# A recommendation tower on one core: ten one-hot tables in place of seven, a narrow gram per sample, and pairs packed through memory

**Trace summary.** How to read it: one execution, slowest core, us unless ns; L and a number is a source line. 1 busy time by engine, 2 the same in 40 slices (tenths; PEclk the granted TensorE clock), 3 DMA queues, 4 the chain that set the end, 5 groups by cost and what they waited for, 6 DMA issues and landing times.

```text
span 440.1 us, 8240 instructions
## 1 busy us (share of the span) xinstructions
PE 375.5 (85%) x3028; PEld 359.7 (82%) x3028; DVE 224.2 (51%) x239; ACT 264.1 (60%) x492; POOL 287.7 (65%) x307
## 2 busy tenths in 40 slices
PE   1862088998999989997999899997999799988997
PEld 1751087898999989996999789997999699988876
DVE  5776412680567136732585166804673158568700
ACT  2111567757676776577467758575675747674812
POOL 5777327777777777777777777777777777770000
PEclk9998589999999999999999999999999999999999
DMA  5457302222222222222222222222222222224000
GB/s 127 158 169 220 122 14 56 66 70 67 61 63 72 62 56 68 72 59 56 66 70 65 54 64 60 76 54 61 62 72 58 55 65 70 64 56 174 0 1 1
DMA packets 23389, 31.75 MB, mean 72 GB/s; under 512 B 9514, under 2 KB 16037, under 8 KB 23370
## 3 DMA queue, kind: packets, MB, share of 16 engines
q0 software_dynamic: 9600, 19.68, 17.1%
q1 hardware_dynamic: 11786, 9.98, 8.0%
q10 hardware_dynamic: 1984, 1.84, 1.3%
HBM read 28.94 MB, written 0.01 MB: 66 GB/s over the span
## 4 chain that ended last, share of the span: by engine, by line
POOL 53%; issue 18%; PE 13%; DMA 11%; DVE 2%; ACT 2%; SPq 0%
POOL emb L373 53%; DMA gram<-in_tbl_dram 11%; PE ps_g L414 3%; PE ps_m L486 3%; DVE emb L627 2%; PE ps_g L457 2%; PE ps_t L430 1%; PE ps_m L462 1%; PE ps_m L464 1%; PE ps_m L463 1%; PE ps_t L512 1%; DMA emb<-in_tbl_dram,ids_all 1%; ACT featT L721 0%; ACT w_high L713 0%; ACT h L787 0%
## 5 line engine op out<-in xcount | busy, mean ns | idle before, releaser
L373 POOL DMA_INDIRECT emb<-in_tbl_dram,ids_all x300 | 286.9, 956 | 107.3 <-issue 90.8
L612 DVE TENSOR_TENSOR onehot<-ps_m,row_id 128x2048 fp32r<-128x2048 f32 x58 | 130.8, 2286 | 41.9 <-PE ps_m L391 41.1
L751 ACT ACTIVATE gram<-ps_g 26x208 f32<-26x208 f32 x224 | 118.0, 527 | 27.8 <-PE ps_g L457 20.1
L457 PE MATMUL ps_g<-featT 128*128 128x104 f32 x1024 | 126.6, 277 | 8.1 <-ACT gram L751 3.0
L457 PEld LDWEIGHTS ps_g<-featT 128*128 128x128 f32 x1024 | 118.5, 192 | 14.0 <-ACT gram L751 8.0
L414 PE MATMUL ps_g<-onehot,table_high 125*128 125x256 f32 x448 | 113.8, 293 | 6.2 <-DVE table_low L684 5.1
L414 PE MATMUL ps_g<-onehot,table_low 125*128 125x256 f32 x448 | 109.1, 282 | 0.0
L414 PEld LDWEIGHTS ps_g<-onehot,table_high 125*128 125x128 f32 x448 | 85.2, 190 | 8.0 <-issue 6.3
L414 PEld LDWEIGHTS ps_g<-onehot,table_low 125*128 125x128 f32 x448 | 85.1, 190 | 0.0
L430 PE MATMUL ps_t<-ident,emb 128*128 128x128 f32 x300 | 46.2, 278 | 35.7 <-ACT featT L729 18.1
L430 PEld LDWEIGHTS ps_t<-ident,emb 128*128 128x128 f32 x300 | 33.4, 142 | 38.3 <-ACT featT L729 18.2
(11 more groups left out here) (50 smaller groups left out, 336.8 us busy)
## 6 DMA issues: line engine op xcount, KB each, us to landing
emb<-in_tbl_dram,ids_all POOLq DMA_INDIRECT x300
gram<-in_tbl_dram SPq DMA_DIRECT2D x9, 500.0 KB
w_quads<-in_w_blocks_dram ACTq DMA_DIRECT2D x1, 1792.0 KB, 7.6
gram<-in_W_top_dram SPq DMA_DIRECT2D x3, 512.0 KB, 21.6
x<-in_dense_t_dram SPq DMA_DIRECT2D x8, 128.0 KB
x<-gram SPq DMA_DIRECT2D x15, 9.0 KB
x<-gram SPq DMA_DIRECT2D x15, 8.0 KB
x<-gram SPq DMA_DIRECT2D x15, 7.0 KB
```

The lines of the kernel that those rows point to most:

```text
L373: pool.indirect_dma_start(out=emb[:, b, f, :], out_offset=None, in_=tables[GATHERED_TABLES[f]][:, :], in_offset=bass.IndirectOffsetOnAxis( ...
L457: last = nc.tensor.matmul(ps_g[n % 2][:, k, 0:PACK * PAIR_G], featT[:, b, s:s + PACK, :], featT[:, b, s:s + PACK, 1:FEATURES], start=True, ...
L612: nc.vector.tensor_tensor(onehot[:, i % ONEHOT_BUFS, :, :], ps_m[i % 2][:, 0:GCOLS].unsqueeze(1).to_broadcast([128, OH_ROWS, GCOLS]), row_ ...
L751: last = nc.scalar.activation(cols[:, s, :, :], ps_g[n % 2][s * ROWS:s * ROWS + PAIR_G, :, s * PAIR_G:(s + 1) * PAIR_G], ACT.Copy)
```

**Timings so far.**

- time, median of 3 runs: 444.04 us (443.21 to 446.24)
- profiled execution, own time: 442.51 us
- profiled execution, span: 440.1 us
- mean granted TensorE clock: 0.981
- TensorE busy (matmuls): 375.5 us, 85%
- VectorE busy: 224.2 us, 51%
- ScalarE busy: 264.1 us, 60%
- GpSimd busy: 287.7 us, 65%
- chain of waits, largest shares: GpSimd 53%, issue 18%, TensorE 13%, DMA 11%

**Task.**

```python
e = jnp.stack([tbl_0[ids[:, 0]], ..., tbl_25[ids[:, 25]]], axis=1)
combined = jnp.concatenate([dense[:, None, :], e], axis=1)          # (2048, 27, 128)
interactions = jnp.einsum('bfd,bgd->bfg', combined, combined)
iu, ju = jnp.triu_indices(27, k=1)
h = jnp.concatenate([interactions[:, iu, ju], dense], axis=1)       # (2048, 351 + 128)
h = jnp.maximum(h @ W_top1 + b_top1, 0.0)                           # 512
h = jnp.maximum(h @ W_top2 + b_top2, 0.0)                           # 256
y = h @ W_top3                                                      # (2048, 1)
```

**Patch.** All ten tables of 1000 rows are looked up by one-hot matmuls, in every group; 16 are gathered. The ids of these tables come in by a layout of their own, one row per table, and one matmul of 256 columns spreads them. The gram of one sample is a matmul of 27 by 27; four samples write to the four quarters of the partitions. One ScalarE copy takes out 64 samples of a tile. The gram of a whole group goes to a scratch tensor in device memory by four DMAs, and three DMAs read it back as 3 x 126 rows of pairs (14 successive columns for each feature, taken cyclically). All copies of transposes are on ScalarE. The last group takes the same way as the others. Several tensors share their room (a table and its low part, for instance). The order of TensorE's program is new. The loops over groups are unrolled.

```diff
-N_ONEHOT = 7
-N_EXTRA = 2
+ONEHOT_TABLES = [f for f in range(N_TABLES) if TABLE_ROWS[f] == SMALL]
+N_ONEHOT = len(ONEHOT_TABLES)
...
 ONEHOT_BUFS = 3
+EARLY = 4
+QUADS = TILE // PACK
+HALVES = 2
+HALF = QUADS // HALVES
+GRAM_K = SLOTS * QUADS
+WIDTH = 14
+PAIR_F = 9
+PAIR_FROM = [0, 9, 17]
...
+            def dump_gram(q):
+                sp.wait_ge(gram_copied, SLOTS * HALVES * (q + 1))
+                for s in range(PACK):
+                    dst = scratch[q % 2][:, :, s * GRAM_K:(s + 1) * GRAM_K]
+                    sp.dma_start(dst, gram[s * ROWS:s * ROWS + FEATURES, :, :]).then_inc(gram_dumped, 16)
+
+            def load_pairs(q):
+                sp.wait_ge(gram_dumped, 16 * PACK * (q + 1))
+                if q >= 1:
+                    sp.wait_ge(h1_made, M1 * q)
+                step = (FEATURES + 1) * GCOLS
+                rows = scratch[q % 2].rearrange("f g n -> (f g n)")
+                for kt in range(PAIR_KT):
+                    at = PAIR_FROM[kt]
+                    block = rows[at * step:(at + PAIR_F) * step].rearrange("(f n) -> f n", n=step)
+                    block = block[:, GCOLS:(WIDTH + 1) * GCOLS].rearrange("f (d n) -> f d n", n=GCOLS)
+                    sp.dma_start(x1[0:PAIR_ROWS, kt, :], block).then_inc(x1_loaded, 16)
...
-            def gram_chunk(q, b, c, first=False, final=False):
-                n = b * CHUNKS + c
-                if not (first and n < 2):
-                    pe.wait_ge(gram_copied, SLOTS * CHUNKS * q + n - 1)
...
-                for k in range(CHUNK):
-                    s = (c * CHUNK + k) * PACK
-                    last = nc.tensor.matmul(ps_g[n % 2][:, k, 0:PACK * PAIR_G], featT[:, b, s:s + PACK, :],
-                                            featT[:, b, s:s + PACK, 1:FEATURES], start=True, stop=True)
-                last.then_inc(gram_made, 1)
+            def gram_quad(t, k):
+                n = HALVES * t + k // HALF
...
+                for s in range(PACK):
+                    sample = featT[:, t % SLOTS, s * QUADS + k, :]
+                    at = k % HALF * FEATURES
+                    last = nc.tensor.matmul(ps_g[n % 2][s * ROWS:s * ROWS + FEATURES, at:at + FEATURES],
+                                            sample, sample, start=True, stop=True)
+                if k % HALF == HALF - 1:
+                    last.then_inc(gram_made, 1)
...
+            for i in range(EARLY):
+                product(0, i)
+            for q in range(GROUPS):
+                transpose_batch(2 * q, 0)
+                transpose_batch(2 * q, 1)
+                product(q, 4)
+                transpose_batch(2 * q, 2)
+                product(q, 5)
+                transpose_batch(2 * q, 3)
+                if q >= 2:
+                    layer3(q - 2)
+                for i in range(6, N_ONEHOT):
+                    product(q, i)
...
+                    gram_and_layer1(2 * q, q - 1)
+                    second_layer_and_transposes(2 * q + 1, q - 1)
+                if q + 1 < GROUPS:
+                    gram_and_products(2 * q + 1, q + 1)
...
         def _(dve):
+                if q >= 1:
+                    for i in range(3, N_ONEHOT):
+                        make_onehot(q, i)
+                        if i == 6:
+                            split_x1(q - 1)
...
         def _(act):
             def copy_gram(t, h):
+                n = HALVES * t + h
+                act.wait_ge(gram_made, n + 1)
...
+                src = ps_g[n % 2][:, 0:HALF * FEATURES].rearrange("p (k g) -> p g k", g=FEATURES)
+                nc.scalar.activation(gram[:, :, at:at + HALF], src, ACT.Copy).then_inc(gram_copied, 1)
```

More of the change, by code:

```diff
@@ L90 @@
[L90 to L113, removed]
@@ L116, in product_banks, with pair_places @@
[L116 to L129, removed]
+PAIR_LOADS = PAIR_KT
+def pair_places(f, d):
+    if f + d < FEATURES:
+        return f, f + d
+    low, high = f + d - FEATURES, f + 1
+    return None if high - low == WIDTH else (low, high)
@@ L131, in pair_row, with accumulator_uses @@
+def pair_row(a, b):
     place = [0] + [t + 1 for t in TABLE_ORDER]
-    i, j = sorted((place[f], place[g + 1]))
+    i, j = sorted((place[a], place[b]))
     return i * (2 * FEATURES - i - 1) // 2 + j - i - 1
-def build(nc, dense_t, ids, tables, w1, w1_blocks, b1, w2, b2, w3, out):
+def accumulator_uses():
+    uses = [("product", 0, p) for p in range(EARLY_PAIRS)]
+    for q in range(GROUPS):
+        uses.append(("product", q, EARLY_PAIRS))
+        if q >= 2:
+            uses.append(("score", q - 2, 0))
+        uses += [("product", q, p) for p in range(EARLY_PAIRS + 1, PRODUCT_PAIRS)]
+        if q >= 1:
+            uses += [("h1", q - 1, m) for m in range(M1)] + [("h2", q - 1, m) for m in range(M2)]
+        if q + 1 < GROUPS:
+            uses += [("product", q + 1, p) for p in range(EARLY_PAIRS)]
+    last = GROUPS - 1
+    uses.append(("score", last - 1, 0))
+    uses += [("h1", last, m) for m in range(M1)] + [("h2", last, m) for m in range(M2)] + [("score", last, 0)]
+    return uses
@@ L137, in build @@
+USES = accumulator_uses()
+def build(nc, dense_t, ids, onehot_ids, tables, w1, b1, w2, b2, w3, scratch, out):
     fp32 = mybir.dt.float32
@@ L188, in build @@
         ident = sb("ident", [128, 128])
[L189 to L201, removed]
+        ident_r = sb("ident_r", [N_ONEHOT, N_ONEHOT], fp32r)
+        ps_t = [pb(f"ps_t{i}") for i in range(2)]
+        ps_g = [pb(f"ps_g{i}") for i in range(2)]
+        ps_a = [pb(f"ps_a{i}") for i in range(2)]
+        ps_s = [pb(f"ps_s{i}") for i in range(2)]
         ids_loaded = sem("ids_loaded")
[L205 removed]
+        oh_ids_loaded = [sem(f"oh_ids_loaded{i}") for i in range(2)]
+        ids_casted = sem("ids_casted")
         gathered = [sem(f"gathered{b}") for b in range(SLOTS)]
@@ L297, in build, with accumulator, product_out @@
+        def accumulator(kind, q, i):
+            return ps_a[USES.index((kind, q, i)) % 2]
+        def product_out(q, i):
+            at = i % 2 * GCOLS
+            return accumulator("product", q, i // 2)[:, at:at + GCOLS]
+        pairs = (slice(0, PAIR_ROWS), slice(0, PAIR_KT), slice(0, GCOLS))
         block = ctx.enter_context(nc.Block())
@@ L354, in _ @@
+            sp.dma_start(ids_all[:, :], ids).then_inc(ids_loaded, 16)
+            load_onehot_ids(0)
+            load_dense(0)
+            for u in range(units):
+                load_unit(u)
+            load_onehot_ids(1)
+            for q in range(GROUPS):
+                if q + 1 < GROUPS:
+                    load_dense(q + 1)
+                if q + 2 < GROUPS:
+                    load_onehot_ids(q + 2)
+                dump_gram(q)
+                load_pairs(q)
             sp.wait_ge(y_copied, GROUPS)
@@ L400, in onehot_product, with accumulator_free @@
-            def onehot_product(q, i, first=False):
-                pe.wait_ge(onehot_made, products_before(q) + i + 1)
-                if first:
+            def accumulator_free(kind, q, i):
+                u = USES.index((kind, q, i))
+                if u < 2:
+                    return
+                before, p, j = USES[u - 2]
+                if before == "product":
+                    pe.wait_ge(products_copied, PRODUCT_PAIRS * p + j + 1)
+                elif before == "h1":
+                    pe.wait_ge(h1_copied, M1 * p + j + 1)
+                elif before == "h2":
+                    pe.wait_ge(h2_copied, M2 * p + j + 1)
+                else:
+                    pe.wait_ge(y_copied, p + 1)
@@ L506, in layer3, with product_step @@
-            def layer3(q, tiles):
-                pe.wait_ge(bank_copied[T_BATCHES % 2], tiles * BANK_BATCHES[T_BATCHES % 2])
+                if i % 2 == 0:
+                    accumulator_free("product", q, i // 2)
+            def product_step(q, i, r):
+                for part in (table_high, table_low):
+                    last = nc.tensor.matmul(
+                        product_out(q, i), part[:, i, r * DIM:(r + 1) * DIM],
+                        onehot[0:OH_PARTS, (N_ONEHOT * q + i) % ONEHOT_BUFS, r, :],
+                        start=(r == 0 and part is table_high), stop=(r == OH_ROWS - 1 and part is table_low))
+                if r == OH_ROWS - 1:
+                    last.then_inc(onehot_used, 1)
@@ new lines, in product, with transpose_batch @@
+            def product(q, i):
+                product_begin(q, i)
+                for r in range(OH_ROWS):
+                    product_step(q, i, r)
+            def transpose_batch(t, i):
+                if i == 0:
+                    pe.wait_ge(gathered[t % SLOTS], 16 * N_GATHERED * (t // SLOTS + 1))
+                n = T_BATCHES * t + i
+                if n >= 2:
+                    pe.wait_ge(transposes_copied, n - 1)
+                for k in range(PER_BANK):
+                    last = nc.tensor.transpose(ps_t[n % 2][:, k * TILE:(k + 1) * TILE],
+                                               emb[:, t % SLOTS, i * PER_BANK + k, :], ident[:, :])
```

(135 more changed lines are left out.)

721 lines of the change are left out of this document (236 added, 485 removed).

**Effect.** Slower: a run takes 5.8% more time than it did.

The changed kernel takes 470.36 us (median of 4 runs, 468.24 to 473.52) against 445.01 us before: a ratio of 1.058, with a 95% interval of 1.050 to 1.066. The span of its profiled execution is 466.4 us, against 440.1 us. Medians here are over all executions of a version; without those more than 1.5% above its fastest none is lower by more than 1.7 us.

The account below looks back on a forecast made before the run. The prediction took gathers to pace the kernel before and TensorE the changed one, at 49 us a group plus 3 us of stall. Start 55, rest of group 0 25, seven groups 356 and tail 26 gave 462 us, between 420 and 505.

Parts of the forecast that it names:

- a gram as dear as before: Gram on TensorE: 512 records of 27 columns at an estimated 0.03 us, 15 us in a group, no gain.
- start with the first products: Opening of the kernel, including the first one-hot products of group 0: 55 us.
- rest of group 0: What remains of group 0 after its first products: 25 us.
- seven groups, less the early products that the last lacks: Seven groups of 52 us, less 8 us for early products missing in the last: 356 us.
- tail: End of the kernel, with dump, load, two layers and scores: 26 us.
- The gathers set the pace before, with TensorE close behind: Kernel before: 38 gathers of 1.26 us make a group 47.8 us; TensorE's product pitch is 2.52 us.
- TensorE's work in a group is 49 us: TensorE per group: products with transposes 24.5 us, both layers 8.5, scores 1, gram 15; about 49 us.
- The rival that I named: Gram: a quad's four narrow matmuls run side by side, 4 us a tile, near 410 us; faster by over 1%: 0.34.
- 3 us of stall in a group: Each group: pairs' way through memory and VectorE's split ahead of three one-hots delay the last products, 3 us added.
- ScalarE's lighter eviction buys nothing: Gram eviction on ScalarE: much lighter, but no gain because ScalarE wasn't the limit.

**Why the prediction came out right, and which of its terms did not.**

The prediction was 462 us, slower; the kernel took 470.4 us against 445.0. **The main cause** is that TensorE, which now sets the pace, loses time to the order of its work. With three changes of order and no change of work the new structure takes 420.4 us, below the kernel before. These are the split of the pairs behind the last one-hot (454.3 us alone), the ids of group 1 cast before the tables (457.5 us alone; both 441.3 us), and each tile's gram in two stretches instead of one (441.3 to 420.4 us).

So the direction came out in good part by luck. The prediction had the kernel slower because of the amount of TensorE's work: a gram as dear as before, 15 us of a group. The gram costs less than half of that, 6.9 us (512 records at 13.4 ns), and by its work the new structure is the faster one. What made it slower were waits that the sum held at 3 us a group or had no term for: 13.3 us of idle time at the start, 26.0 us in which TensorE waits for its instructions, the fall of its clock behind some of these, and 12 us at the end.

The sum against the changed kernel's trace, whose span is 466.4 us (the start up to the end of the ten products of group 0, the rest of group 0 up to the transposes of group 1, the seven groups up to the end of the last gram):

| term | predicted us | measured us |
|---|---|---|
| start with the first products | 55 | 68.5 |
| rest of group 0 | 25 | 24.0 |
| seven groups, less the early products that the last lacks | 356 | 343.6 |
| tail | 26 | 30.3 |

The total is near because the errors of the first and third term, 13.5 us too little and 12.4 us too much, nearly cancel; that too is luck. Point by point:

- *The gathers set the pace before, with TensorE close behind.* Right, and closer than I thought: the kernel before without four gathers of 38 took 46.2 us a group for 47.6. So taking gathers away could give back little from the start; in the changed kernel GpSimd waits 74.5 us for TensorE.
- *TensorE's work in a group is 49 us.* Too much. With the three changes of order a group takes 44.6 us (mean of six) at the full clock, less than those 46.2 us, three more one-hot products included.
- *The gram costs as much as before, 0.03 us a record and 7.5 us a tile.* This term was mis-sized. With all four matmuls of a quad (four samples) in one quarter of the partitions a record costs 28 ns, just my estimate; in four quarters it costs 13.4 ns. The rival that I named, four matmuls side by side and 410 us in all, is real in its mechanism. But a tile's gram then took 4.6 and 5.8 us in a middle group and not 3.4, because TensorE stood idle for 1.3 and 2.0 us in it. Behind the second idle time the clock fell to 1.2 GHz, and the next two products took 4.22 and 2.71 us for 2.38, 2.2 us more. I had no term for either.
- *What the idle time is.* The loading of instructions: all 18 idle times of this kind stand at the same place of a block of 256 records of TensorE, and each ends 2.2 to 2.7 us after a packet of 16,384 bytes has started on the instruction queue. When a record takes 28 ns none of them is left, and with each tile's gram split in two 6.0 us are left of 26.0.
- *What lowers the clock.* In these groups the idle time and not narrow work as such. With the grams split in two the clock was 1.00 throughout six groups. In the changed kernel itself it stayed at 1.00 in the last two of the six groups, with the same stretches of 256 records and no idle time above 1.1 us within them. With the matmuls of a quad in one quarter the two grams of a middle group stood without idle time at 1.00, and the clock fell behind the 1.8 us wait for a one-hot. But not every such wait lowers it (the 1.8 us for a one-hot stand in those last two groups too), and idle time isn't the only way: it also fell where narrow and wide matmuls alternated without a gap in the records. Why it fell there stays open.
- *3 us of stall in a group, since the split of the pairs stands ahead of one-hots.* Right in kind, 1.8 us in size: with the split behind the last one-hot the kernel took 454.3 us, 16 us less.
- *Start 55 us.* Wrong. I read the chain for the tables and missed VectorE's program order: the ids of group 1 were cast behind the split of all tables and weights, and TensorE, which spreads ids two products ahead, waited 13.3 us for it. With these ids cast first that wait was gone and the kernel took 457.5 us.
- *Tail 26 us.* Nearly right, but I did not hold it against the old end. The kernel before copied its last blocks on chip; the new one sends them to memory and back with TensorE idle for 13 us. With the last group's gram not sent to memory the kernel took 454.7 us, and the part from the first layer of group 6 on took 40 us instead of 52.
- *ScalarE's lighter eviction buys nothing.* Its evictions of the gram fell from 118.0 to 17.0 us busy while the groups got longer; no run changed this alone.

**What to carry to other kernels.**

When a change moves the limit to another engine, go through that engine's program order and ask for each wait which instruction of the releasing engine stands in front of the one that is wanted: two such lines cost 29 us here. Very short matmuls are cheap only as long as the loading of instructions keeps up (here a block of 256 instructions was used up in 1.7 us, and 2.2 to 2.7 us passed from a packet's start to the next matmul), and only if one doesn't go back and forth between narrow and wide: stretches of 128 records were right here, 256 and 8 to 16 were not. Look at the granted clock behind each idle gap before putting a price on what follows it. And a total that comes out is no proof of its terms: hold each against its own stretch of the trace.

**What the runs showed of the hardware.**

- Records of 27 columns in four quarters of the output partitions start every 13.4 ns, in one quarter every 28 ns. Of the 16 stretches of 256, with as many weight loads, 15 broke off after 135 to 242 records, with 0.4 to 2.4 us of idle time.
- These breaks stand at the borders of blocks of 256 instructions, at the same records in two versions with different timing, and end 2.2 to 2.7 us (2.2 to 3.0 us in the version with the late split) after a packet of the instruction queue has started.
- Going from wide matmuls to narrow ones in quarters and back costs 0.22 to 0.28 us.
- TensorE's clock fell to 1.2 GHz behind 2 us of idle time in the gram, but also, with no gap in the records, where one wide matmul alternated with eight narrow records: busy for 9.70 of 9.70 us at a granted 0.50. At the end 14 us of waiting let the last first layer take 7.24 us; with wide matmuls that nobody reads in the wait it took 5.84 us.
